# Token mixer: its six summing rounds at other slots of the tile, and attention's first tile projected inside the mixer's last tile

**Profile.** The page is one execution under the profiler, slowest core; times in us unless marked ns, Lnnn a source line. Parts: engine busy times, 40 slices in busy tenths (PEclk is TensorE's granted clock), DMA queues, the critical chain, the costliest instruction groups (busy, mean ns, idle before and its releaser), DMA issues. The chain is left out here.

```text
span 2330.2 us, 42739 instructions
## 1 busy us (share of the span) xinstructions
PE 2189.6 (94%) x13828; PEld 1074.8 (46%) x13828; DVE 1677.4 (72%) x2922; ACT 1520.1 (65%) x2430; POOL 1267.9 (54%) x1141
## 2 busy tenths in 40 slices
PE   6899999987999998899999999999998999999997
PEld 1222222224666665444444444666664444444443
DVE  7777777775788988656667633666666788788775
ACT  4566666666688787446565424677665777777775
POOL 4566667667777778223234301444454566666654
PEclk9999999999999999999999999999999999999999
DMA  5444445441244221312223212222221011111111
GB/s 145 134 134 138 129 136 138 127 125 60 89 130 132 70 68 65 101 48 80 77 91 97 69 50 69 79 80 81 81 82 41 23 51 50 41 50 42 43 36 64
DMA packets 144050, 195.00 MB, mean 84 GB/s; under 512 B 30469, under 2 KB 73957, under 8 KB 143898
## 3 DMA queue, kind: packets, MB, share of 16 engines
q1 hardware_dynamic: 111642, 154.52, 21.8%
q10 hardware_dynamic: 32256, 38.54, 5.7%
HBM read 125.10 MB, written 42.21 MB: 72 GB/s over the span
## 5 line engine op out<-in xcount | busy, mean ns | idle before, releaser
L2293 PE MATMUL f_bank<-f_xs,gu 128*128 128x512 f16 x1408 | 417.0, 379 | 1.6 <-ACT f_firstg L2119 1.1
L371 DVE TENSOR_REDUCE tm_negmax<-tm_s 128x1 f32<-128x512 f32 x512 | 325.5, 682 | 90.7 <-PE tm_s L426 88.4
L321 ACT ACTIVATE tm_prob<-tm_s 128x1024 f32<-128x1024 f32 x256 | 258.6, 1025 | 192.7 <-PE tm_s L446 192.7
L2321 PE MATMUL f_bank<-dn,f_ghi 128*128 128x512 f16 x704 | 265.5, 379 | 1.9 <-DVE f_glo L2228 1.9
L274 POOL TENSOR_TENSOR tm_added<-tm_prob 128x1024 f32<-128x1024 f32 x96 | 224.6, 2354 | 33.8 <-ACT tm_prob L321 33.4
L2083 POOL TENSOR_TENSOR f_firstg<-f_firstg,f_secondg 128x512 f32<-128x512 f32 x88 | 152.4, 1731 | 152.7 <-DVE f_secondg L2212 152.7
L426 PE MATMUL tm_s<-tm_qk 96*128 96x512 f16 x512 | 200.8, 395 | 31.9 <-DVE tm_negmax L371 17.8
L446 PE MATMUL tm_s<-tm_qk 98*128 98x512 f16 x512 | 196.2, 386 | 32.2 <-ACT tm_prob L321 27.3
L2293 PEld LDWEIGHTS f_bank<-f_xs,gu 128*128 128x128 f16 x1408 | 135.9, 98 | 162.8 <-ACT f_firstg L2119 1.5
L2083 POOL TENSOR_TENSOR f_firstu<-f_firstu,f_secondu 128x512 f32<-128x512 f32 x88 | 123.9, 1408 | 64.3 <-DVE f_secondu L2212 64.2
L1048 PE MATMUL a_bankB<-a_wo,a_yThi 128*128 128x512 f16 x512 | 157.1, 389 | 0.0
(11 more groups left out here) (197 smaller groups left out, 5792.5 us busy)
## 6 DMA issues: line engine op xcount, KB each, us to landing
tm_qk<-tm_xs SPq DMA_DIRECT2D x384, 64.0 KB, 2.3
tm_xqk<-in_qk ACTq DMA_DIRECT2D x32, 512.0 KB, 4.7
a_hin<-h SPq DMA_DIRECT2D x64, 256.0 KB, 2.7
a_hres<-h SPq DMA_DIRECT2D x64, 256.0 KB, 3.1
h<-a_hout SPq DMA_DIRECT2D x64, 256.0 KB, 2.5
f_hin<-h SPq DMA_DIRECT2D x64, 256.0 KB, 2.9
f_hres<-h SPq DMA_DIRECT2D x64, 256.0 KB, 2.9
tm_vt<-in_vt ACTq DMA_DIRECT2D x32, 256.0 KB, 2.9
```

The source lines that it names most:

```text
L321: nc.scalar.activation(prob[b][:, 2 * h:2 * h + 2, :], s2[:, i % 2, :, :], ACT.Exp, scale=SCALE).then_inc(exp_done, 1)
L371: nc.vector.tensor_reduce(negmax[u][:, m:m + 1], s1[:, BANK[p], :], AX.X, ALU.max, negate=True).then_inc(s1_read, 1)
L2293: last = nc.tensor.matmul(bank_of(m, i)[:, :], (gate, up)[which][:, j, m * P:(m + 1) * P], xs[g % 2][:, x, j, :], start=x == 0, stop=x == 1)
L2321: last = nc.tensor.matmul(pz[i][:, :], gparts[x][:, (MT * g + m) % RING, i * P:(i + 1) * P], down[w][:, m, :], start=m == 0 and c % 3 == 0 ...
```

**Starting point.**

| what | us |
|---|---|
| median of three runs | 2330.91 |
| the profiled execution's own time | 2331.95 |
| its span in the trace | 2330.2 |
| TensorE busy (PE) | 2189.6 (94%) |
| VectorE busy (DVE) | 1677.4 (72%) |
| ScalarE busy (ACT) | 1520.1 (65%) |
| GpSimd busy (POOL) | 1267.9 (54%) |
| TensorE busy within 40 to 640 us | 538.29 of 600 |

**Task.**

```python
def _L0_tok_ref(qkv):                      # 128 x 96 x 512, 32 channels each of q, k, v
    q, k, v = jnp.split(qkv, 3, axis=1)
    scale = 1.0 / np.sqrt(np.sqrt(32))
    weight = jnp.einsum('bct,bcs->bts', q * scale, k * scale)
    weight = jax.nn.softmax(weight.astype(jnp.float32), axis=-1)
    return jnp.einsum('bts,bcs->bct', weight, v)

h = _L0_tok_ref(x)
h = h + _L0_attn_ref(_layernorm(h), wq, wk, wv, wo)   # layer norm, projection, rope, softmax, output
...
```

**Modification.** The rounds move: values from slots 14, 0, 2, 4 to 14, 0, 3, 5 and sums from 5, 7 to 8, 10; the bank is lent at places 8 to 15 instead of 5 to 12. On ScalarE the copy of the sums goes behind the fifth exponential instead of the fourth, the cast `x_hi` behind the sixth instead of the fifth, the store of a finished tile to the start of a tile. The reciprocals and their way through memory move to the start of the next-but-one tile. GpSimd normalises at the end of its step. In tile 31, attention's first transpose and projection are issued from within the mixer's slots (at slots 4 and 13 on TensorE).

```diff
-    BANK = (1, 2, 0, 1, 2, 0, 1, 0, 1, 0, 1, 0, 1, 2, 0, 1, 2, 0)
-    SUMS_BANK, FIRST_BEHIND_SUMS = 2, 13
+    BANK = (1, 2, 0, 1, 2, 0, 1, 2, 0, 1, 0, 1, 0, 1, 0, 1, 2, 0)
+    SUMS_BANK, LAST_BEFORE_SUMS, FIRST_BEHIND_SUMS = 2, 7, 16
...
     MAXIMA_AT = {9: 0, 1: 1}
-    VALUES_AT = {14: (0, 0), 0: (1, 1), 2: (1, 2), 4: (1, 3)}
-    SUMS_AT = {5: 0, 7: 1}
+    VALUES_AT = {14: (0, 0), 0: (1, 1), 3: (1, 2), 5: (1, 3)}
+    SUMS_AT = {8: 0, 10: 1}
...
         # SyncE, one step
             stack(n + 1, 1 - u, 2)
+            maxima(n, u, 1)
+            inverses(n - 2, u, k - 1)
+            stack(n + 1, 1 - u, 3)
             inverse_rows(n - 2, u, k - 1)
-            maxima(n, u, 1)
-            stack(n + 1, 1 - u, 3)
             stack(n + 2, u, 0)
             maxima(n + 1, 1 - u, 0)
             stack(n + 2, u, 1)
-            inverses(n - 1, 1 - u, k + u - 1)
...
         # GpSimd, one step
             add(n - 1, 2)
+            add(n, 0)
+            add(n, 1)
             if not isinstance(n, int) or n < TILES:
                 normalise(n - 2, u, k - 1)
-            add(n, 0)
-            add(n, 1)
...
         # ScalarE, one step
             for i in range(8):
                 exps(n, i)
                 if i == 2:
                     copy_values(n - 1, 1 - u, k + u - 1)
                     load_values(n + 1, 1 - u)
-                if i == 3:
+                if i == 0:
+                    store(n - 3, 1 - u)
+                if i == 4:
                     copy_sums(n - 1, 1 - u)
                     denominators(n - 1, 1 - u)
-                if i == 4:
+                if i == 5:
                     x_hi(n + 3, 1 - u, k + 1 + u)
-                if i == 5:
                     load(n + 4, u)
-                    store(n - 2, u)
...
         # VectorE, one step
+                if g == 1:
+                    inverse_sums(n - 2, u, k - 1)
                 if g == 2:
                     add_last(n - 1)
-                if g == 14:
-                    inverse_sums(n - 1, 1 - u, k + u - 1)
...
         # TensorE, the first round of the sums
-                        wait(pe, s1_read, use(t + 2, 4) + 1)
+                        wait(pe, s1_read, use(t + 2, LAST_BEFORE_SUMS) + 1)
...
-                if isinstance(n, int) and n == TILES - 1 and g == SLOTS - 1:
+                if isinstance(n, int) and n == TILES - 1 and g == 12:
                     pe.wait_ge(sums_out, n)
...
     # ScalarE, from the mixer into attention
         run(mix, 30, 30)
-        prepare(WO)
         prepare(BEGIN)
         run(step, -5, -4)
-        run(mix, 31, 31)
-        run(step, -3, -3)
+        prepare(WO)
+
+        def between(i):
+            if i == 2:
+                run(step, -3, -3)
+            if i == 7:
+                copy_projected(0, 0)
+
+        mix(31 // 2, 1, between)
+        store(29, 1)
         copy_values(31, 1, 15)
...
     # TensorE, from the mixer into attention
-        run(mix, 28, 31)
-        prepare(BEGIN)
-        run(step, -3, -3)
+        run(mix, 28, 30)
+
+        def between(g):
+            if g == 4:
+                prepare(BEGIN)
+                run(step, -3, -3)
+            if g == 13:
+                run(step, -2, -2)
+
+        mix(31 // 2, 1, between)
         run(mix, 32, 32)
-        run(step, -2, -2)
         sum_probs(31, 0)
         sum_probs(31, 1)
         run(step, -1, 0)
...
```

More of the change, by code:

```diff
@@ L343, in denominators, with step @@
                     .then_inc(dens_in[u], 16)
-        def step(k, u):
+        def step(k, u, between=None):
             n = 2 * k + u
@@ L351, in step @@
                     load_values(n + 1, 1 - u)
-                if i == 3:
+                if i == 0:
+                    store(n - 3, 1 - u)
+                if i == 4:
                     copy_sums(n - 1, 1 - u)
                     denominators(n - 1, 1 - u)
-                if i == 4:
+                if i == 5:
                     x_hi(n + 3, 1 - u, k + 1 + u)
-                if i == 5:
                     load(n + 4, u)
-                    store(n - 2, u)
-        return step, copy_values, copy_sums, denominators
+                if between is not None:
+                    between(i)
+        return step, store, copy_values, copy_sums, denominators
     def vector(dve):
@@ L407, in step @@
                 maxes(n + ahead, (u + ahead) % 2, m)
+                if g == 1:
+                    inverse_sums(n - 2, u, k - 1)
                 if g == 2:
                     add_last(n - 1)
-                if g == 14:
-                    inverse_sums(n - 1, 1 - u, k + u - 1)
+                if between is not None:
+                    between(g)
         return step, inverse_sums, add_last
@@ L837, in x_normalised, with copy_projected @@
                                      bias=shift_by[u][:, :]).then_inc(s["xn_done"], 1)
+        def copy_projected(t, u):
+            copy_q(t, u)
+            copy_kv(t, u)
         def step(k, u, later=None):
@@ L842, in step @@
             copy_kT(n + 1)
-            if rope:
+            if rope and n + 2:
                 copy_q(n + 2, u)
@@ L848, in step @@
                 copy_q(n + 2, u)
-            copy_kv(n + 2, u)
+            if not rope or n + 2:
+                copy_kv(n + 2, u)
             probs_hi(n)
@@ L856, in step @@
                 later(n + 3 - TILES)
-        return prepare, step
+        return prepare, step, copy_projected
     def vector(dve):
@@ L1164, in _ @@
         run(step, -4, -4)
-        run(mix, 30, 31)
-        run(step, -3, 0)
+        run(mix, 30, 30)
+        run(step, -3, -3)
+        run(mix, 31, 31)
+        run(step, -2, 0)
         run(mix, 32, 32)
@@ L1195, in _ @@
         prepare(BEGIN)
-        run(step, -5, -4)
+        run(step, -5, -3)
         run(mix, 31, 31)
-        run(step, -3, -3)
         run(mix, 32, 32)
@@ L1214, in _ @@
     def _(act):
-        mix, copy_values, copy_sums, denominators = mixer.scalar(act)
-        prepare, step = att.scalar(act)
+        mix, store, copy_values, copy_sums, denominators = mixer.scalar(act)
+        prepare, step, copy_projected = att.scalar(act)
         run(mix, -4, -1)
@@ L1259, in _ @@
         run(step, -4, -4)
-        run(mix, 31, 31)
-        run(step, -3, -3)
+        def between(g):
+            if g == 6:
+                run(step, -3, -3)
+        mix(31 // 2, 1, between)
         add_last(31)
         run(step, -2, 0)
-        inverse_sums(31, 1, 15)
+        inverse_sums(30, 0, 15)
         statistics, normalised, low, _, _ = ternary.vector(dve)
@@ L1267, in _ @@
             step(n // 2, n % 2, statistics, normalised, low)
+            if n == 1:
+                inverse_sums(31, 1, 15)
             beside_vector(dve, n)
@@ L2418, in _ @@
         _, tern = ternary.scalar(act)
-        prepare, step = att.scalar(act)
+        prepare, step, _ = att.scalar(act)
         unit_prepare, normalise, step_u = unit_scalar(act)
```

**Outcome.** The kernel now needs 2.2% more time.

| | before | after |
|---|---|---|
| median, us | 2331.38 (2330.85 to 2333.66) | 2382.84 (2379.49 to 2385.08) |
| ratio, 95% interval | | 1.0218 [1.0200, 1.0235] |
| span of the profiled execution | 2330.2 | 2380.1 |
| first to last maximum of the mixer (VectorE) | 14.5 to 515.5: 501.0 | 15.0 to 547.8: 532.8 |
| from there to attention's first output | to 577.0: 61.5 | to 621.1: 73.3 |

The kernel became 51 us slower. In the profiled executions 31.8 us of it arose in the mixer's tiles, 11.8 us between the last maximum and attention's first output, 4.3 us in the rest of attention; the other 2 us of the two spans' difference lie elsewhere.

The account below looks back on a forecast made before the run. The prediction took TensorE to set the mixer's pace: 2330.9 us less 12 over 30 tiles and 2.5 at the end, stated as 2316.5. It predicted 2317 us, range 2301 to 2330.

Parts of the forecast that it names:

- In the mixer TensorE sets the pace: Mixer, steady tile of 15.80 us: score matmuls every 0.22 us, broken by six rounds of about 1.1 us.
- The two stalls that were named: Mixer tile before: TensorE sits 0.46 us behind a VectorE maximum and 0.97 us too long behind a ScalarE exponential.
- The sum of VectorE falls between maxima that slots 6 to 8 need: Changed mixer tile: VectorE's 1.20 us sum falls between these maxima, now on two banks; some 0.6 us stall before slot 8.
- A stall of 0.4 us before slot 10: Changed mixer tile: one of three new TensorE stalls predicted in place of stalls of 1.8 us in all.
- A stall of 0.45 us before slot 14: Changed mixer tile: the longest stall, 0.97 us before, should shrink, the next tile's cast running behind the sixth exponential.
- Tiles of 15.4 us: Mixer: the new stalls replace 1.8 us, so about 15.4 us a tile, 0.4 less, 12 us over 30 tiles.
- 2.5 us won at the end: Mixer's end: TensorE's 2.85 us wait for attention's first rotated queries goes; counted 2.5, as projection delays the last exponential.
- The way to the other side: Mixer: ScalarE's two new waits put exponentials 0.3 us a tile behind, time about 2340 us; slower was given 0.12.
- The sum.: Whole kernel: 2330.9 less 12 for the mixer's tiles less 2.5 at the end, given as 2316.5 us.

**Why the prediction was wrong.**

The prediction was 2317 us, faster, and the kernel took 2382.8, ratio 1.0218. **The main cause** is that VectorE's sum and GpSimd's operations, which were 1.0 us apart in the kernel before, meet in the changed one, and cannot run at once. Moving the sums' rounds from slots 5 and 7 to 8 and 10 frees the buffers of GpSimd's sums later, GpSimd's chain of the tile starts behind the round of slot 10 (its sums wait 198 us in all for those rounds), the normalising product of 1.3 us was put into that chain, and its third sum now begins when VectorE's own sum begins. Whoever comes second waits. When that was VectorE its sum took 3.3 us instead of 1.2, the maxima behind it came late and the tile took 18.1 us instead of 16.1; this befell twelve tiles, which makes, as an estimate, 12 times 2.1 or 25 of the 31.8 us that the mixer's tiles lost, and of the 51 in all. With GpSimd's third sum cut to 16 of 512 columns no steady sum waited, and the ratio fell from 1.0218 to 1.0074. With all work done, and the DMA of the denominators issued one exponential later, so that VectorE meets GpSimd's subtraction (2.1 us, the low part of the tile that comes in) instead, the steady sums took 1.8 to 2.0 us, none 3.3, and the ratio was 1.0090. With VectorE's sum put 0.6 us earlier the long sums went too (1.6 to 1.7 us), but the ratio was still 1.0170: slot 2's maximum, now behind the sum, kept TensorE waiting in slot 5, and tiles took 16.7 to 16.9 us. No run put the normalising product alone back; by the rows it is 1.3 of the 3.3 us by which the third sum came nearer to VectorE's. The Trainium skill says the same of this pair, in "SBUF — State Buffer", section "Who interferes with whom": a VectorE instruction with two SBUF inputs and a GpSimd instruction that reads SBUF exclude each other for the whole instruction, and issue order decides who blocks. The trace agrees: 3.31 us for VectorE where GpSimd was first, 3.44 us for GpSimd's 2.36 us sum where VectorE got in first, though GpSimd's recorded start was there 0.02 us ahead.

Point by point:

- *"In the mixer TensorE sets the pace", with 1.8 us of stalls in a tile of 15.8 us.* That held for the kernel before. The two stalls that were named, 0.46 and 0.97 us, are not the whole 1.8: from start to start TensorE's rows give 0.62, 0.26 and 0.97.
- *The sum of VectorE falls between maxima that slots 6 to 8 need, and costs TensorE 0.6 us before slot 8.* **This step failed.** I took the sum at its 1.20 us and put it into VectorE's queue alone, without laying GpSimd's timeline beside it. In tiles where VectorE came first TensorE's stall was 0.35 us (424.17 less 423.60, less the 0.22 of a matmul); where GpSimd came first VectorE lost 2.1 us more, and so did the tile.
- *A stall of 0.4 us before slot 10.* Measured 0.50 (426.75 less 426.03, less 0.22). It held.
- *A stall of 0.45 us before slot 14.* **This was too small.** Measured 1.19 (431.02 less 429.61, less 0.22). I counted ScalarE's wait for the round of slot 10 and its copy of the sums, but not the DMA of the denominators behind the copy: it waits for the copy's end and is issued in 0.56 us, and the next exponential was held back 0.93 us. With that DMA behind the exponential the gap was gone. So even an undisturbed tile took 16.0 us, and not the 15.4 of the sum; with GpSimd's third sum short, the mixer's maxima still took 505.9 us against 501.0.
- *Tiles of 15.4 us, 0.4 less, 12 us over 30 tiles.* Not in this order of work, even with ScalarE's stall put right: with the DMA moved and the third sum short, tiles stayed at 15.9 us. With the DMA moved and all work done the tile closes a ring of 15.9 us: 8.0 us of GpSimd behind the sums' rounds, 1.1 for VectorE's sum, 6.8 for the maxima and the slots back to the rounds. In the kernel before, GpSimd started 2 us earlier against VectorE's sum, and the ring was open: GpSimd's sums there waited mostly for exponentials, not for the rounds.
- *2.5 us won at the end, since attention's first rotated queries would be ready behind the remaining rounds.* **This failed too.** With the projection inside tile 31 alone the kernel was slower, ratio 1.0019: the copy that starts the rotation stands behind the last exponential, which the projection puts back, and TensorE waited 3.06 us for the queries where it had waited 2.85. The cast of the output weights, moved behind a normalisation that waits for statistics, no longer filled that wait, and TensorE stood 3.78 us in tile 31 instead of 1.99.
- *The way to the other side, 2340 us, through ScalarE's waits for the rounds of slots 5 and 10.* The rounds alone gave a ratio of 1.0202, mostly through GpSimd.
- *The sum.* 2330.9 less 12 less 2.5 is 2316.4, not 2316.5; nothing hangs on it.

Both halves together: 1.0202 for the rounds alone, 1.0019 for the projection inside tile 31 alone, 1.0218 measured. From the last maximum to attention's first output the kernel before took 61.5 us, the rounds alone 71.2, the projection alone 68.4, both 73.3: here too the rounds weigh more, and the halves do not add up. TensorE's stall in tile 31 does divide: 1.99 us before, 4.65 with the rounds alone, 3.78 with the projection alone, 6.43 with both. What the rounds add to it comes by GpSimd again: VectorE waited 5.97 us for the layer norm's reciprocal deviation from GpSimd (5.99 with the rounds alone) where it had waited 2.29, since GpSimd's sums of that tile start behind the round of slot 10. How the rest of the 11.8 us divides stays open. TensorE's granted clock was lower behind tile 31, on average 0.77 over 580 to 600 us against 1.00 before, so part of these 20 us ran at the lower level, 1.2 GHz; TensorE had stood 3.71 us for the queries, until 583.78. With the rounds alone it was 1.00 over the same times and 0.74 over 550 to 570 us, where the changed kernel had 0.83. No run separates the clock from the waits.

**What to carry to other kernels.**

Before moving work on one engine, follow each buffer that it frees to the engine that waits for it, and lay that engine's timeline over VectorE's: the two-input sums of VectorE and GpSimd excluded each other here (3.3 us where 1.2 was needed), and the margin of 1 us between them was part of the schedule. A stall that is taken away is worth little if the tile closes a ring through another engine that is as long; add up the ring first (with the third sum short, ScalarE's 0.93 us gap gone took the tile from 16.0 only to 15.9 us). Count a DMA issue that waits for a copy as time of the engine that issues it, and put it behind the next instruction that does not need it.

**What the runs showed that I had not expected.**

- A difference of less than 0.1 us decides 2.1 us: recorded starts of 420.50 (GpSimd) and 420.52 (VectorE) went VectorE's way, 402.29 and 402.42 GpSimd's; in the other tiles from 91 to 505 us, too, GpSimd went first only where its recorded start led by 0.10 us or more. From it came a steady alternation of tiles of 16.1 and 18.1 us.
- When VectorE waited for one GpSimd instruction, it went ahead of the next: with the denominators' DMA moved, its sum followed GpSimd's subtraction in every steady tile, and the third sum then took 3.34 us instead of 2.36.
- A DMA issue on ScalarE held the next exponential back 0.93 us when it had to wait for the copy ahead of it, and when placed behind that exponential it was issued while the exponential ran (at 401.97, the exponential from 401.70 to 402.72) and the cast behind started 0.15 us after it.
